# A two-layer mixer on one core: where the exponent, the transposes of P, K's cast and the convolution pieces stand in the batch pipeline

### What does this kernel compute?

```python
h = tok(x)                                  # band mix, conv 128 -> 512, selu, @ W2.T
h = h + attn0(layernorm(h))                 # 8 heads of 64, relative positions
h = h + ffn0(layernorm(h))                  # 8 experts of 256, top 2, and a shared one
h = h + attn1(layernorm(h))                 # linear attention over channels
h = h + ffn1(layernorm(h))                  # 64 experts of 64, top 8, capacity 256

# attn0, for each of 16 sequences and 8 heads:
attn = softmax((einsum("ld,md->lm", q + u, k) + einsum("ld,md->lm", q + v, pos)) * 64 ** -0.5)
out = attn @ v
```

### What was edited?

The exponent of unit u moves from step u to step u+1, and its transposes and their copy from step u+1 to step u+2 (`TURN = 2`); the pair's product and all that follows it move one step back too, so that an iteration has 29 steps. `Pm` and `nmax` get four buffers, and VectorE's row minimum waits for the transposes of four units ago, not two. ScalarE's copy of K to half precision moves behind the band's copy of the next projection point, and VectorE's subtraction for K's low half goes one point later. The weights that share out the convolution go from 7 and 12 to 9 and 14 at the projection points, and from 2.9 to 2.6 us less the step's other work in the steps; the total of the convolution's work is the same.

```diff
-STEPS = UNITS + 4
+TURN = 2
+NP = 4
+STEPS = UNITS + TURN + 3
...
-STEP_US, CONV_US = 2.9, 0.077
-weight_of = [24, 4, 4] + [7 if use else 12 for use in PROJ] + [max(2, (STEP_US - step_load(s)) / CONV_US) for s in range(STEPS)]
+STEP_US, CONV_US = 2.6, 0.077
+weight_of = [24, 4, 4] + [9 if use else 14 for use in PROJ] + [max(2, (STEP_US - step_load(s)) / CONV_US) for s in range(STEPS)]
...
-        nmax = sb("nmax", [A, 2])
+        nmax = sb("nmax", [A, NP])
...
-        Pm = area_h[0:A, 10 * TOK:12 * TOK].rearrange("p (j n) -> p j n", j=2)
+        Pm = area_h[0:A, 10 * TOK:].rearrange("p (j n) -> p j n", j=NP)
...
 # TensorE, step s
-                    if ro.a is not None and 1 <= s <= UNITS:
-                        pe.wait_ge(p_ready.h, p_ready.at(ro.a, s))
-                        step(ro, ("T", s - 1), lambda w: turn_p(w, s - 1))
+                    if ro.a is not None and TURN <= s < UNITS + TURN:
+                        u = s - TURN
+                        pe.wait_ge(p_ready.h, p_ready.at(ro.a, u + 1))
+                        step(ro, ("T", u), lambda w: turn_p(w, u))
...
-                    if ro.a is not None and pair_at(s, 2) is not None:
-                        attend_pair(ro, pair_at(s, 2))
+                    if ro.a is not None and pair_at(s, TURN + 1) is not None:
+                        attend_pair(ro, pair_at(s, TURN + 1))
...
 # ScalarE, projection point r
-                    if ro.a is not None and name == "k":
-                        act.wait_ge(k_summed.h, k_summed.at(ro.a, n + 1))
-                        act.activation(K[:, 0, n, :], th[:, n % 2, :], ACT.Copy).then_inc(k_hi_ready.h, 1)
...
                     if ro.tm is not None and r in MIX_AT:
                         tok_band(ro.tm, MIX_AT[r])
+                    name, n = PROJ[r - 1] or (None, 0)
+                    if ro.a is not None and r > 0 and name == "k":
+                        act.wait_ge(k_summed.h, k_summed.at(ro.a, n + 1))
+                        act.activation(K[:, 0, n, :], th[:, n % 2, :], ACT.Copy).then_inc(k_hi_ready.h, 1)
...
 # ScalarE, step s
-                    if ro.a is not None and s < UNITS:
-                        h, j = unit(s)
-                        act.wait_ge(nmax_ready.h, nmax_ready.at(ro.a, s + 1))
-                        act.activation(Pm[:, s % 2, :], Pm[:, s % 2, :], ACT.Exp, bias=nmax[:, s % 2:s % 2 + 1],
-                                       scale=-1.0, accum_out=psums[:, h, j:j + 1]).then_inc(p_ready.h, 1)
                     if ro.a is not None and 1 <= s <= UNITS:
                         u = s - 1
+                        (h, j), n = unit(u), u % NP
+                        act.wait_ge(nmax_ready.h, nmax_ready.at(ro.a, u + 1))
+                        act.activation(Pm[:, n, :], Pm[:, n, :], ACT.Exp, bias=nmax[:, n:n + 1],
+                                       scale=-1.0, accum_out=psums[:, h, j:j + 1]).then_inc(p_ready.h, 1)
+                    if ro.a is not None and TURN <= s < UNITS + TURN:
+                        u = s - TURN
                         bank = wait_full(act, ro, ("T", u))
...
 # VectorE, projection point r
-                    if ro.a is not None and r > 0 and name == "k":
+                    name, n = PROJ[r - 2] or (None, 0)
+                    if ro.a is not None and r > 1 and name == "k":
                         dve.wait_ge(k_hi_ready.h, k_hi_ready.at(ro.a, n + 1))
...
 # VectorE, step s
-                        if s >= 2:
-
-                            dve.wait_ge(p_ready.h, p_ready.at(ro.a, s - 1))
-                            wait_full(dve, ro, ("T", s - 2))
-                        dve.tensor_tensor_reduce(Pm[:, s % 2, :], bank[0:A, 0:TOK], offset_of[:, unit(s)[0], :], -SCORE, 3e38,
-                                                 ALU.add, ALU.min, nmax[:, s % 2:s % 2 + 1]).then_inc(nmax_ready.h, 1)
+                        if s >= NP:
+
+                            wait_full(dve, ro, ("T", s - NP))
+                        n = s % NP
+                        dve.tensor_tensor_reduce(Pm[:, n, :], bank[0:A, 0:TOK], offset_of[:, unit(s)[0], :], -SCORE, 3e38,
+                                                 ALU.add, ALU.min, nmax[:, n:n + 1]).then_inc(nmax_ready.h, 1)
```

More of the change, by code:

```diff
@@ L121, in lone_step @@
 def lone_step(s):
-    return 0.45 * (s < UNITS and s % 2 == 0) + 0.32 * (1 <= s <= UNITS) + 2.5 * (pair_at(s, 2) is not None)
+    return 0.45 * (s < UNITS and s % 2 == 0) + 0.32 * (TURN <= s < UNITS + TURN) + 2.5 * (pair_at(s, TURN + 1) is not None)
 def step_load(s):
@@ L245, in w_uses @@
             out += [(("S", s), t), (("S", s + 1), t)]
-        if attends and 1 <= s <= UNITS:
-            out.append((("T", s - 1), t + 0.7))
+        if attends and TURN <= s < UNITS + TURN:
+            out.append((("T", s - TURN), t + 0.7))
         if mixes and s in order.hid:
             out += [(u, t + 1.2) for u in hid_uses(order.hid[s])]
-        if attends and pair_at(s, 2) is not None:
-            out += [((name, pair_at(s, 2)), t + 2.5) for name in "ON"]
+        if attends and pair_at(s, TURN + 1) is not None:
+            out += [((name, pair_at(s, TURN + 1)), t + 2.5) for name in "ON"]
         if mixes and s in order.down:
@@ L476, in build @@
         f_p = area_k[:, KT * 512:KT * 640].rearrange("p (k n) -> p k n", k=KT)
-        nmax = sb("nmax", [A, 2])
+        nmax = sb("nmax", [A, NP])
         psums = sb("psums", [A, H0, J])
         prec = sb("prec", [A, H0, J])
-        area_h = sb("area_h", [128, 8 * TOK + 4 * TOK])
+        area_h = sb("area_h", [128, 8 * TOK + 2 * TOK + NP * TOK])
         hid = area_h[:, 0:4 * TOK].rearrange("p (j n) -> p j n", j=4)
@@ L1195, in turn_p @@
                 for i in range(J):
-                    last = pe.transpose(w[0:A, i * A:(i + 1) * A], Pm[:, u % 2, i * A:(i + 1) * A], ident[0:A, 0:A])
+                    last = pe.transpose(w[0:A, i * A:(i + 1) * A], Pm[:, u % NP, i * A:(i + 1) * A], ident[0:A, 0:A])
                 return last
@@ L1534, in iteration @@
                 for s in range(STEPS):
-                    g = pair_at(s, 3)
+                    g = pair_at(s, TURN + 2)
                     if ro.a is not None and g is not None:
@@ L2054, in iteration @@
                         bank = wait_full(dve, ro, ("S", s))
-                        if s >= 2:
-                            dve.wait_ge(p_ready.h, p_ready.at(ro.a, s - 1))
-                            wait_full(dve, ro, ("T", s - 2))
-                        dve.tensor_tensor_reduce(Pm[:, s % 2, :], bank[0:A, 0:TOK], offset_of[:, unit(s)[0], :], -SCORE, 3e38,
-                                                 ALU.add, ALU.min, nmax[:, s % 2:s % 2 + 1]).then_inc(nmax_ready.h, 1)
-                    g = pair_at(s, 1)
+                        if s >= NP:
[3 more added lines that the diff above has]
+                                                 ALU.add, ALU.min, nmax[:, n:n + 1]).then_inc(nmax_ready.h, 1)
+                    g = pair_at(s, TURN)
                     if ro.a is not None and g is not None:
-                        dve.wait_ge(p_ready.h, p_ready.at(ro.a, s))
+                        dve.wait_ge(p_ready.h, p_ready.at(ro.a, (g + 1) * PAIR_UNITS))
                         dve.reciprocal(prec[:, 2 * g:2 * g + 2, :], psums[:, 2 * g:2 * g + 2, :])\
@@ L2081, in iteration @@
                         phases_split(ro.next_pair, SPLIT_AT.index(s))
-                    g = pair_at(s, 4)
+                    g = pair_at(s, TURN + 3)
                     if ro.a is not None and g is not None:
```

### What does the profiler show before the change?

The page is one execution under the profiler, slowest core; times in us unless marked ns, Lnnn a source line. Parts: engine busy times, 40 slices in busy tenths (PEclk is TensorE's granted clock), DMA queues, the critical chain, the costliest instruction groups (busy, mean ns, idle before and its releaser), DMA issues. The chain is left out here.

```text
span 2270.9 us, 47537 instructions
## 1 busy us (share of the span) xinstructions
PE 1872.3 (82%) x17168; PEld 1503.8 (66%) x17168; DVE 1471.5 (65%) x4835; ACT 877.0 (39%) x2196; POOL 744.2 (33%) x630
## 2 busy tenths in 40 slices
PE   3687999999899999999999999999988786166660
PEld 2576777877777777778777877787765555144440
DVE  4784365777677767776777677777677777344440
ACT  2353444534353435453545353534344341021120
POOL 1000000005051414232332323232325326768885
PEclk9999999999999999999999999999998998577775
DMA  6763844534243334333342334132300001067665
GB/s 213 268 256 105 282 157 146 168 105 139 84 140 120 111 97 121 120 111 96 112 122 81 110 90 128 59 119 85 109 2 10 7 3 26 8 120 121 114 92 73
DMA packets 167575, 251.56 MB, mean 111 GB/s; under 512 B 67363, under 2 KB 122995, under 8 KB 166592
## 3 DMA queue, kind: packets, MB, share of 16 engines
q10 hardware_dynamic: 43656, 153.58, 20.9%
q0 software_dynamic: 56688, 51.20, 10.6%
q1 hardware_dynamic: 67016, 43.91, 7.4%
HBM read 203.09 MB, written 87.40 MB: 128 GB/s over the span
## 5 line engine op out<-in xcount | busy, mean ns | idle before, releaser
L1023 PE MATMUL Cb<-seq_hi,ring 128*128 128x174 f16 x4356 | 575.2, 240 | 20.5 <-DVE seq_lo L1733 10.4
L1023 PE MATMUL Cb<-seq_lo,ring 128*128 128x174 f16 x2178 | 507.6, 240 | 0.0
L939 POOL DMA_INDIRECT slots_dram<-rows,slot_i x384 | 457.5, 1191 | 121.2 <-issue 121.2
L1023 PEld LDWEIGHTS Cb<-seq_hi,ring 128*128 128x128 f16 x4356 | 388.8, 98 | 52.2 <-DVE seq_lo L1733 11.1
L1544 ACT ACTIVATE area_h<-area_h,nmax 115x345 f32<-115x345 f32 x384 | 223.3, 581 | 489.0 <-DVE nmax L2059 488.8
L927 POOL TENSOR_TENSOR rstd<-ve,minus_half 115x3 f32<-115x3 f32 x64 | 59.0, 922 | 1068.5 <-DVE ve L1801 538.9
L2059 DVE CUSTOM_DVE_ANT_0 area_h<-W,offsets 115x345 f32<-115x345 f32 x384 | 196.6, 513 | 133.9 <-PE W L1023 128.7
L1023 PE MATMUL W<-area_k,qv 64*115 64x345 f16 (+1 forms) x1920 | 255.8, 384 | 8.4 <-ACT area_k L1550 6.1
L1969 DVE SCALAR_TENSOR_TENSOR area_h<-area_h,W 128x345 f32<-128x345 f32 x256 | 131.4, 514 | 147.5 <-ACT area_h L1510 113.0
L1023 PEld LDWEIGHTS Cb<-seq_lo,ring 128*128 128x128 f16 x2178 | 213.1, 98 | 14.4
L1196 PE MATMUL W<-ident,area_h 115*115 115x115 f32 x1152 | 194.5, 278 | 33.4 <-ACT area_h L1544 21.4
(11 more groups left out here) (265 smaller groups left out, 2952.7 us busy)
## 6 DMA issues: line engine op xcount, KB each, us to landing
ring<-filters_dram ACTq DMA_DIRECT2D x252, 512.0 KB, 3.4
slots_dram<-in_empty_slots POOLq DMA_DIRECT2D x8, 1544.0 KB, 14.2
area_k<-slots_dram SPq DMA_DIRECT2D x64, 193.0 KB
filters_dram<-ring ACTq DMA_DIRECT2D x24, 512.0 KB, 4.4
band<-band_dram SPq DMA_DIRECT2D x64, 189.0 KB, 3.3
filters_dram<-offsets ACTq DMA_DIRECT2D x12, 512.0 KB, 4.2
slots_dram<-rows,slot_i POOLq DMA_INDIRECT x384
x_win<-in_xpad SPq DMA_DIRECT2D x16, 252.0 KB
```

The lines of the kernel that those rows point to most:

```text
L939: pool.indirect_dma_start(out=slots_d, out_offset=bass.IndirectOffsetOnAxis(ap=slot_i[parity(b)][:, m:m + 1], axis=0), in_=rows[parity(b)] ...
L1023: return pe.matmul(o, l, r, start=start, stop=stop)
```

### What were the times without the change?

| | us |
|---|---|
| median of 3 runs | 2274.12 (2270.18 to 2274.98) |
| the profiled execution | 2273.06 |
| its span in the profile | 2270.9 |
| TensorE busy | 1872.3 (82%) |
| VectorE busy | 1471.5 (65%) |
| ScalarE busy | 877.0 (39%) |
| GpSimd busy | 744.2 (33%) |

### What did the forecast say?

The prediction took TensorE to set the pace in the middle of the run, with its idle time in the attention steps to win. Its terms, 42 + 6 - 16 = 32 us less, gave 2242 us, with a range of 2218 to 2268.

### Did it help?

Faster: a run takes 2.3% less time than it did.

The changed kernel takes 2219.84 us (median of four runs, 2216.32 to 2220.42) against 2272.22 us for the kernel before beside it: a ratio of 0.9765 with a 95% interval of 0.9749 to 0.9782, or 52 us less.

What follows compares the result with a forecast made beforehand.

Steps and rivals of the forecast that it cites:

- TensorE sets the pace, and its idle time in the batches is what there is to win: Mid-run, TensorE busy 187.4 of 200 us between 1100 and 1300 us; the change can win its idle time in attention steps.
- The gain arrives whole at the end: After about 1900 us a chain of DMA additions follows, untouched by the change, so a gain ahead of it arrives whole.
- Of 63.6 us of waits around P two thirds go, 42 us: In the attention steps, four buffers and later transposes give each wait about 3 us more; 42 of 63.6 us should go.
- a loop through P's two buffers: Row minimum waits for transposes of the unit two before, these for the exponent one step earlier; said to cause 63.6 us.
- the matmuls' 18.7 us for the row minimum: TensorE's waits over the whole run by other matmuls, taken as mostly the scores waiting for their banks: 18.7 us.
- the transposes' 11.2 us: Waits of the transposes of P for the row minimum over the whole run, counted in the loop's 63.6 us: 11.2 us.
- K's cast behind the band's copy, and more convolution there, are worth 6 us: At the projection points, a third of TensorE's 18.3 us wait for the band's copy in the steady stretch goes: 6 us.
- Thinner convolution in the steps costs 16 us: In the steps, waits for a pair's last copy and expert activations are covered less: 16 batches at about 1 us, 16 us.

### Why was the prediction right in direction, and two of its terms were not?

The forecast was 32 us less, 2242 us; it became 52 us less, 2219.84 us, inside the range and near its low end. The main cause of the gain is the lag, the exponent one step and the transposes two steps behind the scores: made alone, it took the kernel from 2273.91 to 2236.72 us, 37 us (the added step shifts the convolution's pieces and the plan of the banks a little, and the exponent and the transposes moved together; those shares were not measured by themselves). Moving K's cast behind the band's copy, made alone, took it to 2248.11 us, 26 us; on top of the other two parts it is worth 14 us.

*TensorE sets the pace, and its idle time in the batches is what there is to win.* Right. From 440 to 1640 us, in the view of busy time by stretch, before:

```profile
core 0: us, PE busy (x) PEld busy (x) DVE busy (x) ACT busy (x) POOL busy (x), PEclk, DMA share, GB/s
...
440.00:1640.00 1200.00, 1131.38 (x11199) 936.66 (x11197) 874.99 (x3031) 529.52 (x1362) 348.18 (x307) 0.99 0.36 108
```

and after:

```profile
440.00:1640.00 1200.00, 1162.40 (x11498) 963.86 (x11498) 901.03 (x3124) 557.02 (x1405) 372.32 (x319) 0.99 0.37 108
```

TensorE went from 94.3% to 96.9% busy there at the same granted clock of 0.99 of full speed, so the clock is not where the time of the whole change came from.

*The gain arrives whole at the end.* Right: from the last transposes of P to the end it is 403 us before and after.

*Of 63.6 us of waits around P two thirds go, 42 us.* The size came near by luck: the lag alone won 37 us, but these waits fell only by half, from 63.6 to 33.4 us with the lag alone and to 31.7 us in the whole change, while the wait for the experts' activations grew by 9 us. With the lag alone TensorE's idle time fell by 20 us, from 398.6 to 378.7 us; the other 17 us are busy time, 1872.3 to 1855.6 us, at a mean granted clock of 0.936 of full speed against 0.930. Whether the lag raised the clock stays open: over all its runs it was 0.934 to 0.936, against 0.929 to 0.934 in those of the kernel before beside them. The reading under the term was wrong in part too. It had the waits come from a loop through P's two buffers, in which the row minimum waits for the transposes of two units before. With four buffers alone and every instruction in its old step the kernel took 2272.69 us against 2274.15 us, a ratio of 0.9992 (0.998 to 1.0005). The buffers bound nothing: VectorE's minimum waited 128.7 us for the scores and not for transposes. What changed with the lag is the order within each engine: the exponent had stood in the same step as the minimum it needs (488.8 us of idle ScalarE ended by the minimum before, 32.0 us after), with the copy of the transposes and the experts' activations behind it. The Trainium skill, page "PSUM — Partial Sum Buffer", section "Engine vs sequencer instructions", says that the queues of ScalarE and VectorE are strict FIFO; the trace agrees for ScalarE, which stood idle 2.18 us ahead of one exponent and ran the copy that follows it in the program only then, at 861.18 us, though the transposes to be copied had ended at 859.19 us. Four buffers without the lag win nothing; what the lag would win with fewer than four was not tried.

The same step took the matmuls' 18.7 us for the row minimum to be the scores', and the transposes' 11.2 us to be waits for the exponent's input. The first were mostly the experts' first matmuls (16.2 us of them by the trace's row for their input `mx_hl`), and by the code neither is a wait for P: both wait until the minimum has read a bank that they are to write. In the whole change the first fell to 5.5 us and the second rose to 15.7 us.

*K's cast behind the band's copy, and more convolution there, are worth 6 us.* This is the step that failed most. The cast alone is worth 26 us in the kernel before and 14 us beside the rest. The prediction took a third of the 18.3 us that TensorE waited for the band's copy between 500 and 1700 us; in the whole change the wait fell to 2.0 us there, and from 40.5 to 18.0 us in the whole span. ScalarE's row would have told it: in the kernel before, only 5 of 64 band copies found ScalarE idle for the band, while ScalarE waited 85.0 us in front of K's casts for K's sum. With the cast behind the copy, and nothing else changed, 52 of 64 band copies found ScalarE idle for the band, and ScalarE waited 31.7 us in front of the casts. TensorE's wait for the copy fell by 18.3 us over the whole span, from 40.5 to 22.2 us, the larger part of the 26 us.

*Thinner convolution in the steps costs 16 us.* Wrong in sign where it was tried alone: the new weights made the kernel 12 us faster (ratio 0.9944, 0.9927 to 0.9961), and beside lag and cast they make no difference that was resolved (2219.84 us with them, 2216.94 us without). TensorE's wait for the experts' activations, which it feared, did rise, from 7.3 to 16.2 us, but it rose to 16.5 us with the lag alone and the old weights too, so it belongs to the lag. With the weights alone TensorE's idle time was 11 us less, and 8.7 us of it are one wait: the matmuls for the next mixer's logits no longer waited for the last rows of the mixer in work (`y`). With lag and cast in place that wait was down to 2.3 us already, and the new weights brought it to 7.3 us while the wait for the band's copy fell from 24.6 to 18.0 us. TensorE's idle time was still 9 us less with them, 348.8 against 357.9 us; its busy time was 13 us more, 1869.8 against 1856.6 us, at a mean granted clock of 0.930 against 0.935. So the idle time won was lost again in busy time; that the weights lower the clock is not shown, as one of the four runs of the whole change had 0.937.

The terms measured add up to 37 us for the lag and 20 us for the cast on top of it, 57 us, with the weights worth between nothing and a loss of a few us beside them, which leaves 52 us; the prediction's 42 + 6 - 16 was too low by the last two. Alone, the three parts win 37 + 26 + 12 = 75 us, more than the 52 us together. That each shortens idle time that another would have taken too is the likely reason, but is not shown for every part.

### What carries over to other kernels?

Before giving a tile more buffers, look at what ends the consumer's idle time: if it is the producer of its input and not the reader of the old buffer, do not expect a gain from the buffers alone (here a ratio of 0.9992), and try to move the step in which the work stands. The Trainium skill, page "Perfetto Trace Analysis", section "Optimization Strategy", says that a gap repeating on the engine that should be busy can mean too few buffers; here TensorE's repeating waits around P did not come from that, as four buffers instead of two left them as they were (21.4 us for the exponent with both). On an engine that works in order, an instruction with a late input delays what stands behind it: put it behind those that are ready, and look for the gain in what these hold up on the pace-setting engine (moving four small casts a batch won 26 us here, where TensorE had waited 40.5 us for the copies behind them).

### What did the runs show of the hardware?

The times of single instructions hardly changed: a row minimum took 513 ns before and 514 ns after, an exponent 581 and 577 ns, the copy of the transposes 443 and 458 ns, and a transpose of P had a median of 264 ns in both. Reading an exponent's row sum out shows as an instruction of its own of 0.19 us, next to 0.58 us for the exponent, but it adds nothing that is seen: where the next copy was ready, it started 0.58 us after the exponent did (860.60 and 861.18 us), while the read-out, from 861.08 us on, was still under way.
